# Attention tiles of four heads of four batches, scored in pairs from two row halves

## The diff under test

A tile now holds four heads of four sequences: tile t takes sequences of pair group t // 2 and heads 4 (t % 2) to 4 (t % 2) + 3. Heads 0 to 3 lie in rows 0 to 63 of `kh` and heads 4 to 7 in rows 64 to 127, so the scores of a tile contract over 64 rows, and `kx` has four slots in place of eight. Tiles t and t + 1 (t even) are scored together by 8 matmuls of 64 rows, 64 columns of output partitions and 256 moving columns in place of 4 of 128 rows and 512 moving columns. The mask matmul contracts over 64 rows too, against `twins` (an identity in each of its four quarters). There are three `psS` banks in turn. `psE` is gone: `decays` writes `psT`, the bank of the transposes, so it stands behind `probs` of the tile before, and ScalarE runs `probs` ahead of `decays`, right behind the first jobs of a step. Values, reciprocals and results are laid out for the new tile; the number and the sizes of the other instructions of a step stay.

```diff
@@ -62,6 +62,7 @@
 NORMED = ("proj", "ff2")
 ORDER = [job for part in sorted(SCHEDULE) for job in SCHEDULE[part]]
 JOB_BANKS = 3
+S_BANKS = 3
 def spread_banks():
@@ -190,15 +191,14 @@
             return stack.enter_context(nc.semaphore(name))
-        psS = [stack.enter_context(nc.psum_tensor(f"psS{n}", [P, TOK], F32)) for n in range(2)]
+        psS = [stack.enter_context(nc.psum_tensor(f"psS{n}", [P, TOK], F32)) for n in range(S_BANKS)]
         psT = stack.enter_context(nc.psum_tensor("psT", [P, TOK], F32))
         psO = stack.enter_context(nc.psum_tensor("psO", [P, TOK], F32))
-        psE = stack.enter_context(nc.psum_tensor("psE", [P, TOK], F32))
         psJ = [stack.enter_context(nc.psum_tensor(f"psJ{n}", [P, TOK], F32)) for n in range(JOB_BANKS)]
         identf = sb("identf", [P, P])
-        identb = sb("identb", [P, P], BF16)
+        twins = sb("twins", [P, P], BF16)
         mask_bias = sb("mask_bias", [P, L, H * S], BF16)
         causal_bias = sb("causal_bias", [P, 2, H * S], BF16)
         keep = sb("keep", [P, 2, H * S])
@@ -218,7 +218,7 @@
         xfT = sb("xfT", [P, TOK])
         yT = sb("yT", [P, TOK])
         kh = sb("kh", [P, L, TOK])
-        kx = [sb(f"kx{n}", [P, H, TOK]) for n in range(L)]
+        kx = [sb(f"kx{n}", [P, HP, TOK]) for n in range(L)]
         vx = [sb(f"vx{n}", [P, BB, HP, VW]) for n in range(L)]
         E = [sb(f"E{n}", [P, H * S + 1]) for n in range(TB)]
         W = [sb(f"W{n}", [P, H * S]) for n in range(TB)]
...
@@ -305,6 +305,9 @@
         affine_done = sem("affine_done")
         stored = sem("stored")
+        def bank(layer, t):
+            return psS[(layer * TB + t) % S_BANKS]
+
         x_groups = (ctx, x)
         def first(i, c):
@@ -364,7 +367,7 @@
                                 sp.wait_ge(layer_zeroed, layer + 1)
                             for h in range(H):
                                 rows = slice(h * DK, (h + 1) * DK)
-                                sp.dma_start(kx[layer][rows, h, :], kh[rows, layer, :]).then_inc(kx_filled[layer], 16)
+                                sp.dma_start(kx[layer][rows, h % HP, :], kh[rows, layer, :]).then_inc(kx_filled[layer], 16)
                     for _, kind, layer, c, which in jobs_in(part, 2):
                         if kind == "var" and (layer, which) == (2, 2) and exists(i, c):
                             sp.wait_ge(affine_done, line(i, 1, c + 1))
@@ -412,27 +415,45 @@
             nc.tensor.matmul(psT[:, TOK - 1:TOK], identf[:], cols[:, HKB, 0:1], start=True, stop=True).then_inc(wT_ready, 1)
             pe.wait_ge(wT_done, WT_DONE)
+            def over_batches(ap):
+                return ap.unsqueeze(1).to_broadcast([S, BT, HP * S])
+
+            def halves(x):
+                return slice(x * S, (x + 1) * S), slice(x * HP * S, (x + 1) * HP * S)
+
             def scores(i, layer, c, t):
-                n = tile_no(i, layer, c, t)
-                after(pe, raw_done, n + 1 - 2)
+                if t % 2:
+                    return
+                n = tile_no(i, layer, c, t)
+                after(pe, raw_done, n - 1)
                 if t == 0:
                     pe.wait_ge(done["key"], job_count(i, "key", layer, c))
                     pe.wait_ge(kx_filled[layer], line(i, 16 * H, 16 * H * (c + 1)))
                     if first(i, c):
                         pe.wait_ge(mask_ready, BT * (layer + 1))
-                nc.tensor.matmul(psS[t % 2][:], identb[:], mask_bias[:, layer], start=True, stop=False, skip_group_check=True)
-                for b in range(BT):
-                    tok = slice((t * BT + b) * S, (t * BT + b + 1) * S)
-                    last = nc.tensor.matmul(psS[t % 2][b * S:(b + 1) * S, :], kh[:, layer, tok], kx[layer][:, :, tok],
-                                            start=False, stop=True, skip_group_check=True)
-                last.then_inc(scores_ready, 1)
+                for x in range(2):
+                    half, own = halves(x)
+                    nc.tensor.matmul(bank(layer, t + x)[:], twins[half], over_batches(mask_bias[half, layer, own]),
+                                     start=True, stop=False, skip_group_check=True)
+                for j in range(BT):
+                    for b in range(BT):
+                        first_token = (t * BT + j * BT + b) * S
+                        tok = slice(first_token, first_token + S)
+                        for x in range(2):
+                            half, _ = halves(x)
+                            last = nc.tensor.matmul(bank(layer, t + x)[b * S:(b + 1) * S, j * HP * S:(j + 1) * HP * S], kh[half, layer, tok],
+                                                    kx[layer][half, :, tok], start=False, stop=True, skip_group_check=True)
+                            if (j, b) == (BT - 1, BT - 1):
+                                last.then_inc(scores_ready, 1)
             def causal(i, layer, c, t):
                 n = tile_no(i, layer, c, t)
+                x = t % 2
+                half, own = halves(x)
                 pe.wait_ge(shift1_done, n + 1)
-                nc.tensor.matmul(psS[t % 2][:], identb[:], causal_bias[:, BMASK[layer]], start=False, stop=True,
+                nc.tensor.matmul(bank(layer, t)[:], twins[half], causal_bias[half, BMASK[layer]], start=False, stop=True,
                                  skip_group_check=True).then_inc(causal_ready, 1)
             def logitsT(i, layer, c, t):
@@ -451,7 +472,7 @@
                 for g in range(HP):
                     for b in range(BT):
                         last = nc.tensor.matmul(psO[b * S:(b + 1) * S, g * VW:(g + 1) * VW],
-                                                PT[t % 2][:, g, b * S:(b + 1) * S], vx[layer][:, t * BT + b, g, :],
+                                                PT[t % 2][:, g, b * S:(b + 1) * S], vx[layer][:, (t // 2) * HP + (g // 2) * BT + b, (t % 2) * 2 + g % 2, :],
                                                 start=True, stop=True)
                 last.then_inc(weighted_ready, 1)
@@ -581,7 +602,7 @@
                 n = tile_no(i, layer, c, t)
                 act.wait_ge(causal_ready, n + 1)
                 after(act, logits_done, n + 1 - TB)
-                nc.scalar.copy(raw[t][:], psS[t % 2][:]).then_inc(raw_done, 1)
+                nc.scalar.copy(raw[t][:], bank(layer, t)[:]).then_inc(raw_done, 1)
             def logs(i, layer, c, t):
                 n = tile_no(i, layer, c, t)
@@ -597,8 +618,9 @@
             def decays(i, layer, c, t):
                 n = tile_no(i, layer, c, t)
                 act.wait_ge(root_done, n + 1)
+                after(act, probs_done, n)
                 after(act, logits_done, n)
-                nc.scalar.activation(psE[:], W[t][:], ACT.Exp, scale=-1.0).then_inc(te_done, 1)
+                nc.scalar.activation(psT[:], W[t][:], ACT.Exp, scale=-1.0).then_inc(te_done, 1)
             def probs(i, layer, c, t):
                 n = tile_no(i, layer, c, t)
@@ -625,7 +647,7 @@
                     for b in range(BT):
                         for e in range(2):
                             nc.scalar.copy(
-                                vx[layer][e * S:(e + 1) * S].rearrange("p (t b) g c -> p t b g c", b=BT)[:, :, b, :, e * DK:(e + 1) * DK],
+                                vx[layer][e * S:(e + 1) * S].rearrange("p (t b) g c -> p t b g c", b=BT)[:, :, b, :, e * (DK + 1):e * (DK + 1) + DK],
                                 src[b * S:(b + 1) * S].rearrange("p (t g e d) -> p t g e d", t=TB, g=HP, e=2)[:, :, :, e, :]
                             ).then_inc(done[kind], 1)
                 elif kind == "attT":
@@ -677,11 +699,11 @@
                 stage(i, r, 2, roots)
                 stage(i, r, 1, keep_raw)
                 jobs(i, PARTS * r)
+                stage(i, r, 3, probs)
                 stage(i, r, 2, decays)
                 norms(i, PARTS * r)
                 jobs(i, PARTS * r + 1)
                 norms(i, PARTS * r + 1)
-                stage(i, r, 3, probs)
                 stage(i, r, 0, exp1)
                 jobs(i, PARTS * r + 2)
                 stage(i, r, 1, logs)
@@ -704,7 +726,7 @@
                 setup(nc.vector.memset(vx[n][:].rearrange("p b g c -> p (b g c)"), 0.0))
                 for e in range(2):
-                    setup(nc.vector.memset(vx[n][e * S:(e + 1) * S, :, :, 2 * DK + e:2 * DK + e + 1], 1.0))
+                    setup(nc.vector.memset(vx[n][e * S:(e + 1) * S, :, :, e * (DK + 1) + DK:(e + 1) * (DK + 1)], 1.0))
                 nc.vector.memset(kx[n][:].rearrange("p h t -> p (h t)"), 0.0).then_inc(layer_zeroed, 1)
@@ -738,14 +760,14 @@
             def max1(i, layer, c, t):
                 dve.wait_ge(scores_ready, tile_no(i, layer, c, t) + 1)
-                nc.vector.tensor_reduce(neg1[:, t], per_head(psS[t % 2][:]), AX_X, ALU.max, negate=True).then_inc(max1_done, 1)
+                nc.vector.tensor_reduce(neg1[:, t], per_head(bank(layer, t)[:]), AX_X, ALU.max, negate=True).then_inc(max1_done, 1)
```

(34 more changed lines are left out.)

## The computation

```python
scores = jnp.einsum('bhqd,bhkd->bhqk', q, k) / math.sqrt(dk)
sc = jax.nn.softmax(jnp.where(damb, scores, NEG), axis=-1) * smb * damb
distcum = jnp.cumsum(sc, axis=-1)
disttot = jnp.sum(sc, axis=-1, keepdims=True)
dist = jnp.sqrt(jnp.clip((disttot - distcum) * pos, 0.0, None))
te = jnp.clip(jnp.exp(dist * gamma), 1e-05, 100000.0)
scores = jnp.where(damb & smb, scores * te, NEG)
att = jnp.einsum('bhqk,bhkd->bhqd', jax.nn.softmax(scores, axis=-1), v)
```

## The kernel as it stood

| | |
|---|---|
| median of 3 runs | 1266.85 us (1266.28 to 1270.64) |
| profiled execution, its own time | 1269.45 us |
| its span in the profile | 1267.3 us |
| TensorE (PE) busy | 1105.0 us, 87% |
| VectorE (DVE) busy | 1100.3 us, 87% |
| ScalarE (ACT) busy | 1003.1 us, 79% |
| GpSimd (POOL) busy | 904.8 us, 71% |
| mean granted clock of TensorE | 0.96 |
| mean time of one: scan, first maximum, first shift (VectorE) | 1453, 661, 687 ns |
| mean time of one: `decays`, `probs` (ScalarE) | 599, 591 ns |

### Its profile

How to read it: one execution, slowest core, us unless ns; L and a number is a source line. 1 busy time by engine, 2 the same in 40 slices (tenths; PEclk the granted TensorE clock), 3 DMA queues, 4 the chain that set the end, 5 groups by cost and what they waited for, 6 DMA issues and landing times.

```text
span 1267.3 us, 23594 instructions
## 1 busy us (share of the span) xinstructions
PE 1105.0 (87%) x6654; PEld 512.4 (40%) x6654; DVE 1100.3 (87%) x2041; ACT 1003.1 (79%) x1845; POOL 904.8 (71%) x993
## 2 busy tenths in 40 slices
PE   3677789999899989989898998989999998999866
PEld 3233344444444444444444444444443444444422
DVE  5676999989898998989899998989899898989561
ACT  2566888888888888888888888888887888888652
POOL 4655978877776877867777787777787687878260
PEclk8779999999999999999999999999999999999977
DMA  5000010100010000000000010001000001000000
GB/s 125 13 17 17 20 25 9 34 17 25 20 30 17 17 27 15 25 23 27 17 26 24 8 32 18 25 18 32 17 20 23 15 25 25 27 18 18 5 13 8
DMA packets 25112, 28.89 MB, mean 23 GB/s; under 512 B 10564, under 2 KB 12532, under 8 KB 25076
## 3 DMA queue, kind: packets, MB, share of 16 engines
q1 hardware_dynamic: 20424, 26.89, 7.9%
q10 hardware_dynamic: 4652, 1.57, 0.7%
HBM read 10.87 MB, written 4.98 MB: 13 GB/s over the span
## 4 chain that ended last, share of the span: by engine, by line
PE 31%; DVE 24%; issue 15%; ACT 14%; POOL 9%; DMA 4%; SPq 2%; DVEq 0%; POOLq 0%; ACTq 0%
POOL tree L928 7%; PE psJ L506 6%; DVE W L756 5%; PE psS L427 5%; DVE neg L777 4%; DVE W L773 4%; PE psJ L497 4%; ACT vx L627 3%; DMA xT<-in_x 3%; DVE E L748 3%; DVE neg L741 3%; PE psO L453 2%; PE psJ L470 2%; PE psT L382 2%; POOL W L943 2%
## 5 line engine op out<-in xcount | busy, mean ns | idle before, releaser
L928 POOL TENSOR_TENSOR tree<-tree 128x128 f32<-128x128 f32 (+1 forms) x384 | 306.6, 799 | 30.1
L936 POOL TENSOR_TENSOR W<-W,decay 128x512 f32<-128x512 f32 x192 | 243.8, 1270 | 75.1 <-DVE W L756 75.1
L756 DVE TENSOR_TENSOR_SCAN W<-E,keep 128x512 f32<-128x512 f32 x192 | 279.0, 1453 | 5.2 <-ACT E L578 5.2
L928 POOL TENSOR_TENSOR tree<-E 128x256 f32<-128x256 f32 x192 | 150.5, 784 | 157.9 <-ACT E L578 156.3
L943 POOL TENSOR_TENSOR W<-W,rden 128x512 f32<-128x512 f32 x192 | 200.1, 1042 | 50.2 <-DVE rden L766 47.1
L427 PE MATMUL psS<-kx,kh 128*64 128x512 f32 x768 | 214.6, 638 | 0.0
L578 ACT ACTIVATE E<-E 128x512 f32<-128x512 f32 x192 | 120.5, 628 | 68.2 <-DVE E L748 67.9
L589 ACT ACTIVATE W<-W,small 128x512 f32<-128x512 f32 x192 | 138.4, 721 | 38.1 <-POOL W L943 36.5
L382 PE MATMUL psT<-identf,W 128*128 128x128 f32 x768 | 124.9, 287 | 40.9 <-DVE W L781 40.9
L773 DVE SCALAR_TENSOR_TENSOR W<-psE,raw 128x512 f32<-128x512 f32 x192 | 130.7, 681 | 30.6 <-ACT psE L601 30.3
L453 PEld LDWEIGHTS psO<-vx,PT 128*64 128x64 f32 x3072 | 107.9, 140 | 112.7 <-issue 92.8
(11 more groups left out here) (105 smaller groups left out, 1630.6 us busy)
## 6 DMA issues: line engine op xcount, KB each, us to landing
kx<-kh SPq DMA_DIRECT2D x384, 32.0 KB, 1.9
xT<-in_ctx SPq DMA_DIRECT2D x16, 256.0 KB, 2.6
xT<-in_x SPq DMA_DIRECT2D x16, 256.0 KB, 2.6
out<-outT SPq DMA_DIRECT2D x16, 256.0 KB, 2.0
skew<-hidden ACTq DMA_DIRECT2D x1, 768.0 KB
hT<-skew ACTq DMA_DIRECT2D x2, 384.0 KB, 5.6
kx<-in_L_xattn_w SPq DMA_DIRECT2D x1, 512.0 KB, 4.2
w1T<-in_L_xattn_w SPq DMA_DIRECT2D x1, 512.0 KB, 5.7
```

What stands on the lines that cost most here:

```text
L756: nc.vector.tensor_tensor_scan(W[t][:, ::-1], E[t][:, 1:H * S + 1][:, ::-1], keep[:, BMASK[layer]][:, ::-1], 0.0, ALU.add, ALU.mult).then_ ...
L928: nc.gpsimd.tensor_tensor(tree[k][:], src[:, :, 0:half], src[:, :, half:2 * half], ALU.add).then_inc(tree_step, 1)
L936: nc.gpsimd.tensor_tensor(W[t][:], W[t][:], decay[:, layer], ALU.mult).then_inc(decay_done, 1)
```

## Measured

Slower: a run takes 3.8% more time than it did.

The changed kernel took 1315.72 us, median of 4 runs (1312.41 to 1317.75), against 1266.89 us before (1266.28 to 1270.64): a ratio of 1.038 (95% interval 1.035 to 1.041), 48.8 us slower.

The account below looks back on a forecast made before the run. VectorE, its work per step serial and untouched by the change, was ranked first, ahead of TensorE. From 1267 us, less 30 of idle time won, plus 10 of longer exponential wait, came about 1247 us, range 1222 to 1274.

Parts of the forecast that it names:

- The relief of TensorE: Mask and scores on TensorE: four array quarters do two tiles in about one's time, saving at most 0.7 us a tile.
- VectorE's idle time: VectorE idles 13.4 us in 200, some 80 us over the span; about 30 us of it would be won.
- The wait for the decay exponential: VectorE's wait for ScalarE's exponential, 20.6 us in 900 before, may grow by about 10 us; hidden in most steps.
- TensorE's lateness: TensorE's lag at the transposes, which began at 652.99 with input ready at 650.13, was taken as gone.
- The slower end: Row halves do not overlap, TensorE lags, shared bank charges 0.3 us in 192 steps: near 1325 us; slower 0.24.
- the new tile shape: Changes of tile shape on TensorE take back an estimated 0.1 us a tile of the scoring gain.

## Looking back

### Why the prediction was wrong

The main cause of the measured 48.8 us: the decay exponential now stands behind the transposes. VectorE's wait for it grew from 30.3 to 80.3 us, while VectorE's busy time stayed the same (1100.3 and 1099.5 us). With the shared bank and its order put into the kernel before and nothing else changed, the time rose by 65.6 us and this wait by 67.9.

- **The relief of TensorE was forecast at up to 0.7 us a tile, 134 us in all, with the row halves overlapping.** Right: a pair's mask and scores take 1.4 us in the trace, as much as one tile did, and their busy time fell by 134 us (289.5 to 155.2).
- **About 30 us of VectorE's idle time were to be won by it.** Direction right, size off: with half of the score columns left out of the kernel before, 16.0 us were won. VectorE was then still idle where it waits for ScalarE's exponential (20.4 us from 200 to 1100 us, 20.6 before) or for a norm, which TensorE's scores do not set.
- **The wait for the decay exponential was to grow by about 10 us.** This is the step that failed: it grew by 50. The forecast put transposes, probabilities and exponential one behind the other, 2.1 us after the shift that the transposes wait for, against 3.2 us of other work on VectorE, and assumed that TensorE would no longer be late. It priced a chain of three instructions and left out the queues that they stand in. Once in each group of 8 sequences VectorE now waits 3.0 to 3.6 us, because the transposes follow a job that waits for ScalarE's copies of the values (3.2 us): they began 4.7 us after the shift. At that place it waited 1.7 us before. About three waits of 0.3 to 0.6 us came on top. In one of them the exponential ends 3.7 us after the shift, with a feed-forward job of 2.07 us ahead of the transposes, of which about 1 us is the lower clock.
- **That TensorE's lateness would be gone was assumed and not worked out.** The new order makes VectorE late whenever TensorE or ScalarE is late ahead of the exponential. Before, the exponential ended 1.4 us ahead of its reader in the middle case of 30 (560 to 740 us) and up to 2.3; in the changed kernel 0.2 us in the middle case, and 12 of 29 times it ended only when VectorE was already there. ScalarE's order alone costs 32.5 us (two variants with the exponential in SBUF, 1332.5 and 1365.0 us). Scoring every pair twice, about 1.4 us more a pair, made the kernel 67.6 us slower, and the same wait rose to 120 us.
- **The slower end was named with about the right size (0.3 us a step, 1325 us) and a wrong condition.** It asked that the row halves do not overlap and that TensorE keeps its lateness. The halves do overlap, and the bank charged its price all the same: 65.6 us over 192 tiles are 0.34 each in the kernel before. So the nearness of 1325 to the measured 1315.7 is in part luck.
- **The clock was not in the sum at all.** In the bank's cost it is a smaller part. With the bank shared in the kernel before, groups at the full clock throughout took 75.4 us against 72.1, an estimated 53 of the 65.6 us. Feeding only 64 of 128 rows cost 38 us with the new tiles scored one by one and `psE` as before (1308.7 us; 1271.1 with all rows fed, same number and columns of matmuls), about half of it with the lower clock, and the rest at the upper level, where each change between 64 and 128 rows cost TensorE 0.09 us; the forecast had allowed 0.1 us a tile, 19 us in all, for the new tile shape. In the changed kernel the clock's share is not measured by itself. Its fall behind TensorE's wait for the next input tile costs nothing there: ten of eleven groups took 74.8 to 75.1 us, with it or without it, and filling that wait with matmuls left the time (1314.7 us). Two other low stretches remain in each group, one of them ahead of the late exponential of the feed-forward step, and what they cost is open.
- **The parts do not add.** Shared bank alone +65.6 us, new tiles alone +42, both without pairs +132, and pair scoring takes 84 of that away again. The gain that the change was to bring is real, and large in a kernel that has both costs, but it pays back costs that the change itself makes.

### What to carry to other kernels

A PSUM bank that two stages share is also an order between them: before giving one up, ask how far ahead of its reader the writer used to run, and what stands in the queues of every engine on the new path, at the worst place of the loop and not in the average step. Price a new dependency from the trace's start times of that path, not from the sum of its durations. To test one part of a change, put it alone into the kernel before: here that gave the cause in one run, while undoing it in the changed kernel brought in a new cost that hid the answer in the total time. Compare a repeated group with and without a fall of the clock inside one run: that prices the clock without an experiment.

### What the runs showed of the hardware

- Rows fed matter for the granted clock, as a tendency. With tiles scored one by one, and mask, scores and causal matmuls over 64 rows, the mean clock of a run was 0.92 to 0.94; over 128 rows, with the same matmuls otherwise, 0.96 to 0.97. After the same wait of 1.4 to 1.8 us for a DMA the clock fell to 0.50 (1.2 GHz) in seven of eleven groups with 64 rows and in four of eleven with 128; in the others it stayed at 1.00 (2.4 GHz). The Trainium skill, "TensorE: Matmul & The Clock Gate", Part 1, ties the clock to how busy the engine has been of late; the runs agree as far as the clock falls after waits, and show besides that a busy time with half of the rows in use held it less often.
- Changing between matmuls over 64 and over 128 rows cost TensorE 0.09 us each time (0.95 against 0.86 us from start to start ahead of the mask, 0.32 against 0.23 behind the causal matmul).
- Eight f32 matmuls of 64 rows, 64 output partitions and 256 columns, in four quarters of the array, took 1.09 us, as much as two of 128 rows, 64 output partitions and 512 columns (1.08 us).
- A low mean clock need not mean a slower kernel: with half the score columns left out it was 0.93 against 0.96, and the kernel was 16 us faster. The falls still cost about 1.3 us a group there.
- VectorE's logits (two inputs, 128x512) took 684 ns with one input in PSUM and 1130 ns on average with both in SBUF, beside a busy GpSimd. The Trainium skill, "SBUF — State Buffer", section "Who interferes with whom", says that a VectorE instruction with two SBUF inputs contends with a GpSimd instruction that reads SBUF. The durations fit it; no run here had GpSimd idle.
